# The last attention round in two halves of the queries

**Trace summary.** The page is one execution under the profiler, slowest core; times in us unless marked ns, Lnnn a source line. Parts: engine busy times, 40 slices in busy tenths (PEclk is TensorE's granted clock), DMA queues, the critical chain, the costliest instruction groups (busy, mean ns, idle before and its releaser), DMA issues.

```text
span 239.3 us, 4978 instructions
## 1 busy us (share of the span) xinstructions
PE 220.7 (92%) x1656; PEld 120.5 (50%) x1656; DVE 175.9 (73%) x408; ACT 195.4 (82%) x372; POOL 188.6 (79%) x201
## 2 busy tenths in 40 slices
PE   8999699999999999998999899999988999999963
PEld 3954589999999999983321111211111131131302
DVE  1779648788897687776667868776797787878652
ACT  2497779966667677778999899999999999999950
POOL 7660588888887766995999999999899999999700
PEclk9979979999999999999999999999999999999995
DMA  6998214673247545605950147610475001001011
GB/s 197 467 416 313 75 45 171 244 259 109 72 120 215 151 121 150 192 27 166 249 127 22 33 101 200 171 39 22 132 197 154 14 0 48 0 0 48 1 44 51
DMA packets 18765, 30.88 MB, mean 129 GB/s; under 512 B 3104, under 2 KB 15296, under 8 KB 18480
## 3 DMA queue, kind: packets, MB, share of 16 engines
q1 hardware_dynamic: 16128, 25.61, 32.9%
q0 software_dynamic: 2272, 4.66, 7.9%
q10 hardware_dynamic: 336, 0.25, 0.4%
HBM read 13.27 MB, written 4.65 MB: 75 GB/s over the span
## 4 chain that ended last, share of the span: by engine, by line
PE 52%; ACT 25%; DVE 10%; issue 8%; DMA 4%; SPq 1%
ACT shared L1062 24%; PE ps L769 15%; PE ps L780 15%; PE ps L863 8%; PE ps L837 5%; DMA x_sb<-x_tiles 3%; DVE ps L1324 2%; PE ps L758 2%; DVE qT_sb L1341 2%; PE ps L874 2%; PE ps L680 2%; DMA shared<-xn_scr,source_i 1%; PE ps L700 1%; PE ps L895 1%; PE ps L671 1%
## 5 line engine op out<-in xcount | busy, mean ns | idle before, releaser
L1062 ACT ACTIVATE shared<-ps 128x1024 f32<-128x1024 f32 x128 | 119.1, 1075 | 3.3 <-DVE ps L1324 2.9
L1324 DVE TENSOR_TENSOR ps<-ps,mend_sb 128x256 f32<-128x256 f32 (+1 forms) x128 | 69.5, 561 | 29.1 <-PE ps L837 27.2
L863 PE MATMUL ps<-shared,v_sb 128*18 128x512 f32 x512 | 67.4, 598 | 0.6 <-ACT shared L1062 0.6
L409 POOL DMA_INDIRECT shared<-xn_scr,source_i x39 | 49.2, 1261 | 21.9 <-DVE source_i L1163 9.5
L1025 ACT ACTIVATE shared<-ps,shared 128x128 f32<-128x128 f32 x156 | 44.6, 369 | 18.5 <-PE ps L769 16.7
L837 PE MATMUL ps<-stacked 64*128 64x512 bf16 x256 | 49.2, 386 | 8.9 <-ACT shared L1062 4.0
L837 PEld LDWEIGHTS ps<-stacked 64*128 64x128 bf16 x256 | 12.2, 93 | 77.4 <-ACT shared L1062 72.1
L769 PE MATMUL ps<-shared 128*128 128x128 f32 x312 | 42.2, 279 | 0.2 <-issue 0.2
L1181 DVE COPY shared<-panels 128x1156 f32 x37 | 34.1, 921 | 10.3 <-DVE y_rows L1247 5.6
L780 PE MATMUL ps<-shared 128*128 128x128 f32 x312 | 41.4, 276 | 0.0
L769 PEld LDWEIGHTS ps<-shared 128*128 128x128 f32 x312 | 39.1, 196 | 2.0 <-issue 1.0
(11 more groups left out here) (182 smaller groups left out, 243.6 us busy)
## 6 DMA issues: line engine op xcount, KB each, us to landing
panels<-weights SPq DMA_DIRECT2D x1, 4624.0 KB, 17.7
stacked<-parts SPq DMA_DIRECT2D x36, 128.0 KB, 3.3
stacked<-early SPq DMA_DIRECT2D x36, 128.0 KB, 3.2
stacked<-stacked SPq DMA_DIRECT2D x4, 768.0 KB, 4.1
y_scr<-y_rows SPq DMA_DIRECT2D x19, 128.0 KB
x_sb<-x_tiles SPq DMA_DIRECT2D x4, 256.0 KB, 4.7
xn_scr<-x_sb SPq DMA_DIRECT2D x2, 512.0 KB, 6.0
panels<-x_tiles SPq DMA_DIRECT2D x1, 1024.0 KB
```

The source lines that it names most:

```text
L409: nc.gpsimd.indirect_dma_start(x_rows[:, i % X_SLOTS, :], None, xn_scr, bass.IndirectOffsetOnAxis(ap=source_i[:, i:i + 1], axis=0)).then_i ...
L863: last = nc.tensor.matmul(ps[32 * g:32 * g + 2 * VW, out_bank(round), :], v_flat[:, at:at + 2 * VW], probs_fast[:, duo % DUO_SLOTS, g // 2 ...
L1062: nc.scalar.activation(probs_fast[:, duo % DUO_SLOTS, couple, :, :], ps[:, score_bank(n):score_bank(n) + 2, :], ACT.Exp).then_inc(fast_pro ...
L1324: nc.vector.tensor_tensor(both, both, mend_sb[:, mends].unsqueeze(1).to_broadcast([P, 2, mends.stop - mends.start]), ALU.mult).then_inc(fa ...
```

**Timings so far.**

| what | value |
|---|---|
| median of 3 runs (lowest, highest) | 241.21 us (240.38, 241.77) |
| profiled execution: its own time, its span | 240.92 us, 239.3 us |
| PE (TensorE matmul) busy | 220.7 us, 92% |
| ACT (ScalarE) busy | 195.4 us, 82% |
| DVE (VectorE) busy | 175.9 us, 73% |
| POOL (GpSimd) busy | 188.6 us, 79% |
| exponential, L1062 | 128 of 1075 ns each |

**Computes.**

```python
x = L0_attn_x                       # (4, 512, 128)
xn = layernorm(x)
# attention: 4 batches, 16 heads of 8, 512 queries and keys
q = xn @ Wq; latent = (xn @ Wk + xn @ Wv) @ W_down_kv
k = latent @ W_up_k; v = latent @ W_up_v
scores = clip(q @ k.T * scale) * decay          # decay = exp(-1e-4 * |i - j|)
attn = softmax(scores) @ v @ Wo
# feed-forward: 8 experts, the best 2 of each token, then a layer norm
ffn = layernorm(sum_of_top2_experts(xn) + xn) * ln_w + ln_b
return x + attn + ffn
```

**Change tried.** The 16 units of the last round cover four heads by 256 queries, in place of two heads by 512: first the eight units of queries 0 to 255, then those of queries 256 to 511. Each half has its sums in a bank of its own (6 and 7). A unit has four score matmuls of 256 columns in place of two of 512; its value products (four heads by 256 columns) are made unit by unit. Where a unit has no query on the side that has to be mended, the mend is left out and the exponential waits for the scores alone; this is so for eight of the 16 units, and four of the others mend 1024 columns. The first half is taken, divided, turned back and projected beside the last units, the second half behind them, with four idle products of TensorE ahead of its projection. The projection and the addition of batch 2 stand some units earlier.

```diff
--- before.py
+++ after.py
@@ -278,14 +278,34 @@
 
         VALUE_PARTS = {5: (2, 0), 7: (2, 1), 11: (3, 0), 13: (3, 1)}
         KEEP_VALUES = {8: (2, 0), 9: (2, 1), 14: (3, 0), 15: (3, 1)}
-        PROJECT_PARTS = {91: (0, 0), 93: (0, 1), 107: (1, 0), 109: (1, 1), 123: (2, 0), 125: (2, 1)}
+        PROJECT_PARTS = {91: (0, 0), 93: (0, 1), 107: (1, 0), 109: (1, 1), 119: (2, 0), 120: (2, 1)}
         PROJECT_ROUNDS = (4, 5, 6)
-        ADD_PARTS = {95: (0, 0), 96: (0, 1), 113: (1, 0), 114: (1, 1), 126: (2, 0), 127: (2, 1)}
+        ADD_PARTS = {95: (0, 0), 96: (0, 1), 113: (1, 0), 114: (1, 1), 121: (2, 0), 122: (2, 1)}
 
         ADDED_BEFORE = {6: 2, 7: 4}
 
-        LAST_PROJECTION = (3, 4)
+        LAST_PROJECTION = (6, 4)
         HALF = S // 2
+        LATE_BANKS = (6, 7)
+
+        LATE_FROM = UNITS - ROUND_UNITS
+        LATE_TAKE, LATE_DIVIDE, LATE_BACK, LATE_PROJECT = 124, 125, 126, 128
+
+        def late_unit(n):
+
+            half, past = divmod(n - LATE_FROM, 2 * QT)
+            second, tile = divmod(past, QT)
+            return half, GROUPS - 2 + second, tile
+
+        def mended(n):
+
+            if n < LATE_FROM:
+                return True
+            half, _, tile = late_unit(n)
+            return (folding(tile) == RIGHT) == (half == 0)
+
+        def mends_until(n):
+            return sum(mended(k) for k in range(n + 1))
 
         def round_at(n, at):
 
@@ -313,7 +333,7 @@
             return RIGHT if tile < QT // 2 else LEFT
 
 
-        IDLE = (10, 3)
+        IDLE = (10, 3, 4)
 
         QK_BANKS = ((4, 5), (6, 7), (2, 3), (6, 7))
         V_BANKS = (4, 5)
@@ -832,6 +852,18 @@
                     elif n == 1:
                         pe.wait_ge(xT_read, WORK)
 
+                    if n >= LATE_FROM:
+                        half, group, tile = late_unit(n)
+                        fold, queries = folding(tile), slice(half * HALF, (half + 1) * HALF)
+                        for couple in range(2):
+                            pair = (2 * group + couple) % COUPLES
+                            for head in range(2):
+                                rows = slice(head * HEAD_ROWS, (head + 1) * HEAD_ROWS)
+                                last = nc.tensor.matmul(ps[:, score_bank(n) + head, couple * HALF:(couple + 1) * HALF],
+                                                        stacked[rows, b % 2, KEYS, pair, tile * P:(tile + 1) * P],
+                                                        stacked[rows, b % 2, fold, pair, queries], start=True, stop=True)
+                        last.then_inc(fast_scores, 1)
+                        return
                     for head in range(2):
                         rows = slice(head * HEAD_ROWS, (head + 1) * HEAD_ROWS)
                         last = nc.tensor.matmul(ps[:, score_bank(n) + head, :], stacked[rows, b % 2, KEYS, pair, tile * P:(tile + 1) * P],
@@ -865,6 +897,33 @@
                                                 start=tile == 0 and not second, stop=tile == QT - 1 and second == 1, skip_group_check=True)
                     last.then_inc(fast_used, 1)
 
+                def outputs_late(duo):
+
+                    if duo == LATE_FROM // 2:
+                        bank_free(ROUNDS - 1)
+                    elif duo == LATE_FROM // 2 + QT:
+                        pe.wait_ge(out_ready, 2 * (B - 1))
+                    for couple in range(2):
+                        pe.wait_ge(fast_probs, 2 * duo + couple + 1)
+                        half, group, tile = late_unit(2 * duo + couple)
+                        for g in range(GROUP):
+                            b, h = divmod(group * GROUP + g, HEADS)
+                            at = ((b * QT + tile) * HEADS + h) * 2 * VW - group % 2 * VW
+                            last = nc.tensor.matmul(ps[32 * g:32 * g + 2 * VW, LATE_BANKS[half], half * HALF:(half + 1) * HALF],
+                                                    v_flat[:, at:at + 2 * VW],
+                                                    probs_fast[:, duo % DUO_SLOTS, couple, g % 2, g // 2 * HALF:(g // 2 + 1) * HALF],
+                                                    start=tile == 0 and group % 2 == 0, stop=tile == QT - 1 and group % 2 == 1,
+                                                    skip_group_check=True)
+                    last.then_inc(fast_used, 1)
+
+                def project_last(half):
+
+                    pe.wait_ge(attnT_ready, 2 * B - 1 + half)
+                    for t in (2 * half, 2 * half + 1):
+                        last = nc.tensor.matmul(ps[:, LAST_PROJECTION[half], t * D:(t + 1) * D], attnT[:, TILES - QT + t, :], wo_sb,
+                                                start=True, stop=True)
+                    last.then_inc(wo_psum, 1)
+
                 def project_part(b, half):
                     pe.wait_ge(attnT_ready, 2 * b + half + 1)
                     round = PROJECT_ROUNDS[b]
@@ -884,17 +943,18 @@
                         scores(n)
                     duo, odd = divmod(n - OUTPUTS_AFTER, 2)
                     if 0 <= duo < DUOS and not odd:
-                        outputs(duo)
+                        if 2 * duo < LATE_FROM:
+                            outputs(duo)
+                        else:
+                            outputs_late(duo)
                     if n in VALUE_PARTS:
                         value_part(*VALUE_PARTS[n])
                     if n in PROJECT_PARTS:
                         project_part(*PROJECT_PARTS[n])
-                for half in range(2):
-                    pe.wait_ge(attnT_ready, 2 * B - 1 + half)
-                    for t in (2 * half, 2 * half + 1):
-                        last = nc.tensor.matmul(ps[:, LAST_PROJECTION[half], t * D:(t + 1) * D], attnT[:, TILES - QT + t, :], wo_sb,
-                                                start=True, stop=True)
-                    last.then_inc(wo_psum, 1)
+                    if n == LATE_PROJECT:
+                        project_last(0)
+                idle_products(IDLE[2])
+                project_last(1)
             with pe.Else():
                 narrow(WORK - 2)
                 narrow(WORK - 1)
@@ -1052,7 +1112,10 @@
             with act.If(fast == 1):
                 for n in range(UNITS):
                     duo, couple = divmod(n, 2)
-                    act.wait_ge(fast_fixed, n + 1)
+                    if mended(n):
+                        act.wait_ge(fast_fixed, mends_until(n))
+                    else:
+                        act.wait_ge(fast_scores, n + 1)
                     if n == 1:
                         act.wait_ge(y_psum, WORK)
                     if n == 3:
@@ -1319,6 +1382,18 @@
                         queries, mends = slice(0, (tile + 1) * P), slice((1 - tile) * P, 2 * P)
                     else:
                         queries, mends = slice(tile * P, S), slice(2 * P, (6 - tile) * P)
+                    if n >= LATE_FROM:
+                        if mended(n):
+                            half, _, tile = late_unit(n)
+                            if folding(tile) == RIGHT:
+                                queries, mends = slice(0, (tile + 1) * P), slice((1 - tile) * P, 2 * P)
+                            else:
+                                queries, mends = slice(tile * P - HALF, HALF), slice(2 * P, (6 - tile) * P)
+                            v.wait_ge(fast_scores, n + 1)
+                            both = ps[:, score_bank(n):score_bank(n) + 2, :].rearrange("p h (c q) -> p h c q", c=2)[:, :, :, queries]
+                            factors = mend_sb[:, mends].unsqueeze(1).unsqueeze(1).to_broadcast([P, 2, 2, mends.stop - mends.start])
+                            nc.vector.tensor_tensor(both, both, factors, ALU.mult).then_inc(fast_fixed, 1)
+                        return
                     v.wait_ge(fast_scores, n + 1)
                     both = ps[:, score_bank(n):score_bank(n) + 2, queries]
                     nc.vector.tensor_tensor(both, both, mend_sb[:, mends].unsqueeze(1).to_broadcast([P, 2, mends.stop - mends.start]),
@@ -1341,9 +1416,35 @@
                     nc.vector.tensor_tensor(into, turned[:, :, 0:2 * VW].rearrange("p c (a w) -> p c a w", a=2)[:, :, :, 0:HD],
                                             inv_fast[:].unsqueeze(3).to_broadcast([P, BLOCKS, 2, HD]), ALU.mult).then_inc(fast_done, 1)
 
+                def take_late(half):
+                    queries = slice(half * HALF, (half + 1) * HALF)
+                    v.wait_ge(fast_done, ROUNDS - 1)
+                    v.wait_ge(fast_used, DUOS - QT * (1 - half))
+                    nc.vector.transpose(out_heads[:, queries], ps[:, LATE_BANKS[half], queries]).then_inc(fast_heads, 1)
+
+                def invert_late(half):
+                    blocks = slice(half * BLOCKS // 2, (half + 1) * BLOCKS // 2)
+                    v.wait_ge(fast_heads, 2 * ROUNDS - 1 + half)
+                    sums = turned[:, blocks, 0:2 * VW].rearrange("p c (a w) -> p c a w", a=2)[:, :, :, HD]
```

(41 more changed lines are left out.)

**Estimate beforehand.** ScalarE, and nearly TensorE, were taken to set the pace up to the last exponential, with a serial chain behind it. A 2.5 us gain there less about 1.0 given back nets 1.5 us: 239.7 us, range 238.5 to 241.1.

**Effect.** Change in run time: -0.49%.

| | before | after the change |
|---|---|---|
| median of 12 runs each, us | 240.80 | 239.81 |
| ratio after to before | | 0.9951, 95% interval 0.9934 to 0.9969 |
| profiled execution: its own time, its span, us | 240.92, 239.3 | 240.62, 238.9 |
| PE, ACT, DVE busy, us | 220.7, 195.4, 175.9 | 219.9, 195.7, 175.2 |

The kernel became 0.5% faster: 1.0 us by the medians, 1.2 us by the ratio, 0.75 to 1.6 us by its interval. The changed kernel's profiled execution was the slowest of its twelve, so its span says little of the gain. The busy times hardly moved, so what counts is order. The chain of waits at the end of the changed kernel (start us, us, engine and line) answers to the earlier trace rows; L912 are the late value products, L1423, L1429, L1435 and L1448 VectorE's take, inversion, division and turn back, L923 the last projection, L1442 its addition.

What follows compares the result with a forecast made beforehand.

Steps and rivals of the forecast that it cites:

- The tail: Behind the last exponential, up to the last addition: 5.75 us falls to 3.2 us, a gain of 2.5 us.
- the products': Behind the last exponential only one unit's value products of 256 columns remain, about 0.6 us, half of a duo's 1.10.
- VectorE's term: Between the last products and the last projection: VectorE's part falls from 2.1 to about 1.4 us.
- The take: VectorE's first step behind the last products: a take of 256 queries costs 0.44 us.
- inversion and division: VectorE's steps behind the last take: forecast to halve in time with half the size.
- The wide mends: In odd units of the first half: widest mends take 1.2 to 1.4 us and come about 0.3 us late, twice.
- the moved projections: In the last sixteen units: two batch projections, 0.71 us each, find no slack, about 0.4 us more than before.
- Shorter matmuls: In the last sixteen units: twice as many, shorter matmuls cost 0.1 to 0.2 us more; TensorE just becomes the bound.
- the forecast of 1.0: In the last sixteen units: matmuls, batch projections and late mends, overlapping, give back about 1.0 us of the gain.
- The clock: In the last projection of one half: 0.7 us if the idle products hold TensorE's clock.
- The other side: Products of 256 columns don't cost half: at 2.3 us a duo, eight duos lose 3.8 us, kernel 242.5; slower, chance 0.09.

**Why the prediction was right in its size, and where it was not.**

**The main cause.** The kernel became about 1 us faster because the first 256 queries of the last round are now finished (taken, divided, turned back, projected, added) beside the last units, and only the second 256 behind them. With the units left in halves but both halves finished behind the last unit, the kernel took 241.05 us, ratio to the kernel before 1.0005 (0.9987 to 1.0022), against 0.9951 (0.9934 to 0.9969) for the change: without this step no gain is left that the interval would show, at most 0.3 us.

The traces divide the gain further. The time from the last exponential to the last addition, the tail, fell from 5.80 us (5.28 in a second trace of the kernel before) to 3.58. Of that, 0.72 us goes with this step, 0.4 to 0.9 with TensorE's clock, and 0.6 with the halves themselves: 4.89 us in the kernel before at full clock, 4.30 with both halves finished behind the last unit. Ahead of the last exponential 0.87 us was given back. The whole stage, from the start of the nineteenth exponential from the end to the last addition, became 0.8 to 1.35 us shorter. For the step alone the times say more than the traces (1.2 us between the medians, against 0.7); this is not settled.

The forecast was 239.7 us, 1.5 less than the 241.21 that it started from. The median is 239.81, but the kernel before took 240.80 in the twelve runs beside it, so the gain is 1.0 us by the medians and 1.2 by the ratio (0.75 to 1.6). That the two times lie 0.1 us apart is in part luck.

**The tail, forecast to fall from 5.75 to 3.2 us.** Right in mechanism, 0.4 us short in size; the gain was 2.2 us by the first trace and 1.7 by the second, not 2.5. By parts, in the first trace of the kernel before and in the changed kernel: products behind the exponential 1.15 to 0.72 us, VectorE with its hand-overs 2.11 to 1.69, projection 2.12 to 0.75, addition 0.42 in both. The mis-sized terms are the products', forecast 0.6 us, and above all VectorE's, forecast 1.4 us. The take was forecast well, at 0.44 us, but inversion and division were forecast to halve, and they don't. First the take, inversion and division of the kernel before, then those of half the size after the change:

```profile
231.79 0.72 DVE L1329 STREAM_TRANSPOSE out_heads<-ps 128x512 f32<-128x512 f32 x1 [1.91 <-PE ps L863]
232.54 0.35 DVE L1334 RECIPROCAL inv_fast<-out_heads 128x32 f32<-128x32 f32 x1
232.93 0.42 DVE L1341 TENSOR_TENSOR qT_sb<-out_heads,inv_fast 128x256 f32<-128x256 f32 x1
```

```profile
232.93 0.45 DVE L1423 STREAM_TRANSPOSE out_heads<-ps 128x256 f32<-128x256 f32 x1 [0.61 <-PE ps L912]
233.41 0.25 DVE L1429 RECIPROCAL inv_fast<-out_heads 128x16 f32<-128x16 f32 x1
233.70 0.29 DVE L1435 TENSOR_TENSOR qT_sb<-out_heads,inv_fast 128x128 f32<-128x128 f32 x1
```

So 0.15 to 0.2 us of each step does not depend on the size. Inversion and division account for 0.16 us of the 0.29 that VectorE's term was short; the hand-over from the last product to the take, 0.10 us in place of 0.02, for another 0.08. The Trainium skill, page "VectorE: DVE Perf Modes", section "The TRN2 errata — SBUF-src ops pay a fixed extra latency per instruction", puts the time of an fp32 tensor_tensor add at (N + 151) cycles of 0.96 GHz; these traces agree for multiplications too: the division took 0.29 and 0.42 us at 128 and 256 columns, and the mend, which works in PSUM, 0.43, 0.69 and 1.23 us at 256, 512 and 1024, against 0.29, 0.42, 0.69 and 1.22 us at 128, 256, 512 and 1024 by that formula.

**The wide mends, those of 1024 columns, forecast at 1.2 to 1.4 us each and about 0.3 us late, twice, in the odd units of the first half.** Right: 1.23 us each, and ScalarE waited 0.38 and 0.32 us ahead of units 113 and 117 (the last round is units 112 to 127). An odd unit's scores come behind the output products, so its mend starts later. In the chain of waits ahead of unit 113, L862 are scores, L895 output products, L1395 the mend:

```profile
214.54 0.22 PE ps L862 x4
214.76 0.98 PE ps L895 x8
215.74 0.34 PE ps L862 x4
...
216.11 1.25 DVE ps L1395
```

With tile 1 of the keys ahead of tile 0, which puts these mends at units 112 and 116, ScalarE waited there 0.11 us and not at all. The exponentials ended only 0.25 us sooner, as other waits grew. A third wait of the changed kernel, 0.28 us ahead of unit 122, was not foreseen as such. The chain ahead of it; L912 are output products, L933 the two projections of batch 2, moved to within one unit of each other:

```profile
220.68 0.99 PE ps L912 x16
221.67 0.33 PE ps L862 x4
221.99 0.64 PE ps L933 x4
222.63 0.33 PE ps L862 x4
222.96 0.99 PE ps L912 x16
223.95 0.64 PE ps L933 x4
224.59 0.56 PE ps L862 x8
...
225.17 1.25 DVE ps L1395
```

TensorE has no gap there, and the scores of unit 122 come late to a wide mend. The forecast gave the moved projections about 0.4 us more than before. By this wait it is less: 0.28 us, where the kernel before waited 0.21 us, ahead of unit 125, behind the same two projections. No run put the projections back, so what they cost by themselves is not shown. With the four wide mends cut to half of their columns the three waits were replaced by one of 0.29 and one of 0.14 us, and the stage was 0.64 us shorter; the time, 239.50 us, could not tell that from the changed kernel's.

**Shorter matmuls, forecast to cost TensorE 0.1 to 0.2 us more for a duo and to make it just the bound.** Wrong: sixteen products of 256 columns took 0.99 us on the chain, eight of 512 took 0.98, and four score matmuls 0.33 against 0.32 for two. They did not make TensorE the bound: it was busy 7.13 of the 7.95 us from 213.05 to 221.00, and without a gap, for 5.44 us, in the stretch with the two projections that follows. The Trainium skill, page "TensorE: Matmul & The Clock Gate", section "Wait — 56ns, not 53.3ns?", gives the step between matmuls at full clock as the columns over 2.4 GHz and about 2.5 ns. By that, an estimate, eight more products at half the width cost 0.02 us; the trace agrees, with 0.01. It differs in the whole: eight such steps of 512 columns would take 1.73 us by the rule, and the eight took 0.98, as they overlap (599 ns each on average in the kernel before). The 0.87 us given back was near the forecast of 1.0 although this term was nil and that of the projections smaller: that sum came out by luck too.

**The clock, forecast to hold if the idle products hold it.** It stood at 1.00 in the last projection, which took 0.73 us, but in the trace without the idle products it did so too: TensorE idled 1.69 us, the projection took 0.73 us again, and the kernel took 239.90 us against 239.81. In the kernel before TensorE idled 2.11 us, and the clock was at 0.50 when the projection began in one trace and fell in the middle of it in the other. In these traces the shorter VectorE part thus lets the projection start before the clock falls, which is 0.4 to 0.9 us of the tail's gain. In the times it was not seen: eight idle products added to the kernel before gave 241.10 us, ratio 1.0001 (0.9974 to 1.0027).

**The other side.** The forecast's way to a slower kernel was that products of 256 columns would cost more than half of those of 512. They cost half. What keeps the gain down in the traces is the 0.87 us given back, most of it by the mends, which the halves concentrate: eight units have none, four have 1024 columns.

**Left open.** The give-back of the wide mends is shown by the waits in the traces, not by times. How often and how early the clock falls at the end of the kernel before in the timed runs is not settled; by the interval of the run with idle products it costs at most 0.6 us there.

**What to carry to other kernels.**

Where a pipeline ends in a serial chain over one last result, cut that result into parts and finish the first part beside the last units of work. Don't count on a step of half the size taking half the time: here 0.15 to 0.2 us of each VectorE step stayed. When units are reshaped so that one engine's work comes unevenly, look at the widest of them: an average with slack (VectorE was 73% busy) does not help a unit whose scores come late, and putting the widest ones where their input comes early took away most of two of the three waits in the trace, though only 0.25 of their 0.70 us reached the last exponential, as the next bound was near.

**What the runs showed of the hardware that was not expected.**

The value products of 256 columns cost half of those of 512 to within 1% here: sixteen took 0.99 us, eight of twice the width 0.98. Two inversions issued by VectorE without a wait between them took 0.36 us together, one alone 0.25; two divisions 0.46, one 0.29; two takes 0.78, one 0.45: the second adds 0.11, 0.17 and 0.33 us. TensorE's granted clock stayed at 1.00 over an idle stretch of 1.69 us in one trace of the changed kernel. In the kernel before, with 2.1 us, it was at 0.50 at the end of the stretch in one trace and still at 1.00 in the other, where it fell during the work that followed.
